# Graph layer with attention and experts: the attention terms of a step spread by 4 matmuls of 48 columns instead of 12 of 16

**Profiler page.** How to read it: one execution, slowest core, us unless ns; L and a number is a source line. 1 busy time by engine, 2 the same in 40 slices (tenths; PEclk the granted TensorE clock), 3 DMA queues, 4 the chain that set the end, 5 groups by cost and what they waited for, 6 DMA issues and landing times. The chain is left out here.

```text
span 3814.2 us, 65560 instructions
## 1 busy us (share of the span) xinstructions
PE 2844.5 (75%) x15687; PEld 1877.5 (49%) x15688; DVE 2230.5 (58%) x4646; ACT 1270.9 (33%) x2615; POOL 2336.4 (61%) x2161
## 2 busy tenths in 40 slices
PE   4888857988888888898766676777776325999940
PEld 2444423555545454455544454454554324888830
DVE  5999975666666656566555555555555961111148
ACT  2333314544454454544333333333333001222210
POOL 2777746766666666666777777777776582000046
PEclk9999977999998999999777777777777557999975
DMA  4000004544444444444444544444544035777734
GB/s 129 31 28 28 31 24 119 122 113 112 118 118 112 111 110 114 116 112 114 121 121 122 120 122 122 122 121 121 122 121 109 29 128 176 233 233 233 232 127 137
DMA packets 335330, 451.46 MB, mean 118 GB/s; under 512 B 113998, under 2 KB 247660, under 8 KB 335190
## 3 DMA queue, kind: packets, MB, share of 16 engines
q0 software_dynamic: 91088, 256.16, 25.5%
q1 hardware_dynamic: 172806, 128.68, 11.4%
q10 hardware_dynamic: 71328, 65.57, 6.9%
HBM read 395.09 MB, written 56.69 MB: 118 GB/s over the span
## 5 line engine op out<-in xcount | busy, mean ns | idle before, releaser
L920 POOL DMA_INDIRECT rows_g<-node_rows,idx x1568 | 1702.8, 1086 | 683.6 <-issue 468.0
L1142 PE MATMUL p_m<-msg,sel 128*128 128x264 f32 x3520 | 1176.5, 491 | 203.2 <-DVE msg L1112 203.2
L1142 PEld LDWEIGHTS p_m<-msg,sel 128*128 128x128 f32 x3520 | 808.2, 241 | 373.3 <-issue 216.7
L1112 DVE TENSOR_TENSOR msg<-rows_g,msg 128x1024 f32<-128x1024 f32 x440 | 538.0, 1223 | 209.9 <-ACT msg L1015 197.5
L1133 PEld LDWEIGHTS p_sp<-adm_parts,sel_t 128*128 128x128 bf16 x5304 | 209.0, 98 | 425.9 <-issue 405.1
L1037 DVE TENSOR_TENSOR sel<-iota_bf,dst_t 128x512 f32<-128x512 bf16 x441 | 304.7, 691 | 186.4 <-issue 159.1
L1015 ACT ACTIVATE msg<-lg 128x32 f32<-128x32 f32 x440 | 99.7, 227 | 861.3 <-DVE lg L1106 793.3
L1133 PE MATMUL p_sp<-adm_parts,sel_t 128*128 x5304 | 243.2, 172 | 180.1 <-DVE lg L1106 168.3
L964 ACT ACTIVATE apart<-dst_all,iota_neg 128x512 bf16<-128x512 bf16 x443 | 319.3, 721 | 160.3 <-issue 94.8
L980 ACT ACTIVATE qfeat<-p_scr 128x512 f32<-128x512 f32 x442 | 241.4, 597 | 320.8 <-PE p_scr L1159 249.1
L967 ACT ACTIVATE sel_t<-apart,ones 128x512 bf16<-128x512 bf16 x443 | 319.7, 722 | 30.4
(11 more groups left out here) (304 smaller groups left out, 3179.9 us busy)
## 6 DMA issues: line engine op xcount, KB each, us to landing
dst_all<-dst_bc ACTq DMA_DIRECT2D x444, 128.0 KB
wa<-in_L_ffn_w_dram SPq DMA_DIRECT2D x64, 512.0 KB, 3.9
wb<-in_L_ffn_w_dram SPq DMA_DIRECT2D x64, 512.0 KB, 5.1
rows_g<-node_rows,idx POOLq DMA_INDIRECT x1568
xs<-slot_x SPq DMA_DIRECT2D x64, 256.0 KB, 3.2
slot_y<-ysb POOLq DMA_DIRECT2D x64, 256.0 KB, 4.5
bb<-in_L_ffn_b_dram SPq DMA_DIRECT2D x64, 128.0 KB, 5.1
qs<-qn_dram ACTq DMA_DIRECT2D x14, 512.0 KB, 4.5
```

Source lines behind the costliest of these rows:

```text
L920: pool.indirect_dma_start(rows_g[:, j, u, :], None, node_rows, bass.IndirectOffsetOnAxis(ap=idx[j][:, u:u + 1], axis=0)).then_inc(gathered ...
L1112: dve.tensor_tensor(m4, g3[:, :, 0:D].rearrange("p u (h e) -> p u h e", h=H), msg[j % 2][:, :, D:ROW].unsqueeze(3).broadcast_to([P, TC, H, ...
L1142: mm = pe.matmul(p_m[j % 2][:, 0:ROW], sel[j][:, u, :], msg[j % 2][:, u, :], start=(u == 0), stop=(u == TC - 1))
```

**Starting point.**

| | before |
|---|---|
| time, median of 3 runs | 3817.04 us (3812.58 to 3821.25) |
| profiled execution | 3815.88 us, span 3814.2 us |
| TensorE matmul busy | 2844.5 us (75%) |
| VectorE busy | 2230.5 us (58%) |
| ScalarE busy | 1270.9 us (33%) |
| GpSimd busy | 2336.4 us (61%) |
| granted TensorE clock, mean | 0.831 of full speed |

**Task.**

```python
xw = (x @ W).reshape(N, H, C)
a_src = jnp.einsum('nhc,hc->nh', xw, att_src)
a_dst = jnp.einsum('nhc,hc->nh', xw, att_dst)
e = a_src[src] + a_dst[dst]
e = jax.nn.leaky_relu(e, NEG_SLOPE)
m = jax.ops.segment_max(e, dst, num_segments=N)
ex = jnp.exp(e - m[dst])
alpha = ex / (segment_sum(ex, dst)[dst] + EPS)
out = jax.ops.segment_sum(xw[src] * alpha[:, :, None], dst, num_segments=N)
...
# beside it: a linear-attention mixer over all nodes, then a layer norm, a gate and 16 experts
```

**Patch.** The three parts of a tile's terms are no longer accumulated in PSUM. One matmul of 48 columns for each tile writes the three products side by side, and VectorE adds them up with a reduction of PSUM (128 x 192 elements in, 64 out) into SBUF, from which the logits are then made. The wait for the spread comes ahead of the wait for the gathered chunk. To make room, an unused BF16 copy of the identity is dropped, a row of indices is cut from 128 to 16 elements, and `y_t` shares the buffers of `q_gram`.

```diff
-        iota_row = sb("iota_row", [P, P])
+        iota_row = sb("iota_row", [P, NEXP])
-        ident_bf = sb("ident_bf", [P, P], BF16)
...
+            ends = [sb(f"ends{i}", [P, TC, 2 * H], ctx=c) for i in range(2)]
...
-            y_t = [sb(f"y_t{i}", [P, GW], ctx=c) for i in range(2)]
+            y_t = q_gram
...
             def p_e(j):
-                return p_sp[j % 2][:, 0:TC * 2 * H]
+                return p_sp[j % 2][:, 0:TC * 3 * 2 * H]
...
                     select(s + 1, j1)
+                    dve.wait_ge(dst_spread, s + 1)
+                    dve.tensor_reduce(ends[j % 2][:], p_e(j).rearrange("p (u r a) -> p u a r", u=TC, r=3), AXX, ALU.add)
+                    dve.drain()
                     dve.wait_ge(chunks_in, need)
-                    dve.wait_ge(dst_spread, s + 1)
                     g3 = rows_g[:, bass.ds(slot, 1), :, :].rearrange("p a u f -> p (a u) f")
-                    pe3 = p_e(j).rearrange("p (u a) -> p u a", u=TC)
+                    pe3 = ends[j % 2]
...
                     for u in range(TC):
-                        for part in range(3):
-                            mm = pe.matmul(p_e(j)[:, u * 2 * H:(u + 1) * 2 * H], sel_t[j][:, u * P:(u + 1) * P],
-                                           adm_parts[:, bass.ds(b, 1), part, :].rearrange("p a f -> p (a f)"), start=(part == 0), stop=(part == 2))
+                        mm = pe.matmul(p_e(j)[:, u * 6 * H:(u + 1) * 6 * H], sel_t[j][:, u * P:(u + 1) * P],
+                                       adm_parts[:, bass.ds(b, 1), :, :].rearrange("p a r f -> p (a r f)"), start=True, stop=True)
                     mm.then_inc(dst_spread, 1)
```

More of the change, by code:

```diff
@@ L317, in _ @@
                 dve.wait_ge(iotas, 1)
-                dve.tensor_copy(iota_row[:], iota_i[:])
+                dve.tensor_copy(iota_row[:], iota_i[:, 0:NEXP])
                 dve.tensor_copy(iota_bf[:], iota_i[:])
@@ L322, in _ @@
                 dve.wait_ge(ident_ready, 1)
-                dve.tensor_copy(ident_bf[:], ident[:])
                 for half in range(2):
@@ L1391, in _ @@
                 dve.memset(zf[:], 0.0)
-                dve.tensor_scalar(offs[:], iota_row[:, 0:NEXP], float(EXP_TILES * SLOT_ROWS), None, ALU.mult)
+                dve.tensor_scalar(offs[:], iota_row[:], float(EXP_TILES * SLOT_ROWS), None, ALU.mult)
                 dve.drain()
@@ L1413, in choose @@
                         dve.tensor_tensor(oh[k][:, span, :], idf[:, span, k:k + 1].broadcast_to([P, TP, NEXP]),
-                                          iota_row[:, 0:NEXP].unsqueeze(1).broadcast_to([P, TP, NEXP]), ALU.is_equal)
+                                          iota_row[:].unsqueeze(1).broadcast_to([P, TP, NEXP]), ALU.is_equal)
                     dve.drain()
@@ L1456, in _ @@
                 dve.tensor_tensor(top_w[:, :, 1:2], top8[:, :, 1:2], top8[:, :, 0:1], ALU.subtract).then_inc(tops, 1)
-                dve.tensor_scalar(tf[:], iota_row[:, 0:NEXP], -float(EXP_TILES * SLOT_ROWS), None, ALU.mult)
+                dve.tensor_scalar(tf[:], iota_row[:], -float(EXP_TILES * SLOT_ROWS), None, ALU.mult)
                 dve.drain()
@@ L1472, in _ @@
                 dve.tensor_tensor(base[:], ends[:], tf[:], ALU.subtract)
-                dve.tensor_scalar(moved[:], iota_row[:, 0:NEXP], float(EXP_TILES), None, ALU.mult)
+                dve.tensor_scalar(moved[:], iota_row[:], float(EXP_TILES), None, ALU.mult)
                 dve.drain()
```

**Effect.** New time over old: 0.9813, so faster.

The changed kernel takes 3746.42 us (median of 8 runs, 3744.12 to 3751.16) against 3818.56 us before: a ratio of 0.9813, 95% interval 0.9802 to 0.9823, 72 us less. The forecast was 3782 us, 3755 to 3825. The profiled execution took 3752.88 us, with a span of 3751.2 us.

A forecast was written before the change was run, and what follows sets the result against it. TensorE was taken to bound the steps with queries, GpSimd's gathers the later ones. Matmuls save 42 us, the reduction costs 5, so 37 less, taken as 35 for TensorE's waits on ScalarE: 3782 us, range 3755 to 3825.

The forecast's parts named there:

- the steps with queries: Edge steps from about 600 to 1790 us, 209 steps: TensorE, busy 90%, is the only place where the change can gain.
- the later steps: Edge steps after the queries: GpSimd issues gathers with only fixed issue gaps between them, so their length should stay.
- The time of the matmuls: TensorE, steps with queries: four matmuls take 0.14 us instead of 0.34, 0.20 us less a step, 42 us over 209.
- the 5 us for the reduction: VectorE, steps with queries: 0.43 us with drain, on the path only the 12 times TensorE waits for messages.
- the feared loss by a lower one: Steps with queries: a lower granted clock could eat the gain, a hundredth of it being worth about 12 us.
- idle about 2 us a step: Later stretch: VectorE waits about 2 us a step for gathered rows, and the reduction comes ahead of that wait.
- The strongest way to slower: Query stretch: the loop VectorE, ScalarE, VectorE sets the pace in 129 steps, 0.43 us each, 3872 us; slower 0.15.

**Why the prediction was wrong: half of the gain came where none was forecast.**

The change took 72 us off (3818.56 to 3746.42 us; by the profiled spans 63 us), not 35. It has two causes of about equal size: TensorE makes the attention terms in less time, which shortened the steps with queries by 38 us, and VectorE's added reduction moved its message multiply against the gathers of GpSimd, which became 43 ns shorter each (1.118 to 1.075 us) and shortened the later steps by 34 us. The second is the main cause of the miss.

**The steps with queries: the sum came out, in part by luck.** The prediction said that TensorE sets the pace there, that four matmuls for twelve save 0.20 us a step or 42 us, that VectorE's reduction costs about 5 us of it, and took 35 us. The stretch went from 1171 to 1133 us, 38 less. The time of the matmuls was well estimated: they stand 0.19 us a step less ahead of the next weight load (0.28 to 0.09 us, medians). With the reduction in place the step from twelve matmuls to four measured 41 us, and the reduction put on top of twelve matmuls 3 us. Taken in the other order the terms are quite different: four matmuls without the reduction (two of the three parts left out of the sum) gave 78 us, and the reduction then cost 40 us (1094 us without, 1133 us with it). So the 5 us for the reduction hold only beside twelve matmuls. It also lengthens a step of VectorE that waits for nothing by 0.7 us (3.33 to 4.05), not by 0.43: the reduction itself takes 0.35 us as estimated, but the next operation now starts 0.35 us behind it. And the 78 us are about twice the matmuls' own 0.19 us in 205 steps, 39 us. Without the reduction the granted clock of the stretch was 0.96 instead of 0.92, which by the prediction's 12 us for a hundredth would be some 48 us, an estimate; no run separates the clock from the matmuls. In the changed kernel the clock was 0.93, so the feared loss by a lower one did not come.

**The later steps: this step failed.** The prediction read that GpSimd issues gathers there with only its fixed gaps between them, and concluded that the stretch should stay as long as it was. The first half is right: the stretch is 826 gathers times (their mean length + 0.305 us) in the kernel before, the changed one and all five experiments, to within two gathers (in that with the weights in PSUM, the gap is 0.308 us). The mistake was to take the length of a gather as given. It was 1.118 us on average where an undisturbed one takes 0.95; nearly all of the difference is time in which VectorE's message multiply held it. It became 1.075 us, which makes 35.5 us over the stretch, where 33.8 were measured. This is the main cause of the missed half. The prediction also took VectorE to be idle about 2 us a step there, waiting for rows, and so the reduction to be free. That is so in 151 of the 199 steps from 1780 to 2780 us; the other 48 wait for no chunk, and in these the reduction moved the multiply most.

**That the multiply holds the gathers is shown.** With one of its inputs moved to PSUM, at the same length of 1.22 us, it held none of the 216 gathers that started in it, the mean of all gathers fell to 0.97 us, and the later stretch from 1175 to 1052 us. The Trainium skill, "SBUF — State Buffer", section "Who interferes with whom", says that a VectorE instruction with two SBUF inputs contends with a GpSimd instruction that reads SBUF, and one with at most one such input, outside VectorE's 2-port modes, does not. The runs agree with that rule, if the gather counts as such a GpSimd instruction; it takes its indices from a tile in SBUF.

**That the reduction shortens the holds is shown, too, and that the start of the multiply decides.** With the reduction and twelve matmuls the later stretch was 1141 us, as in the changed kernel; with four matmuls and no reduction it was 1185 us. Both of these kernels keep the rearranged buffers and the earlier wait for the spread, so these have no part in it. The reduction moves the multiply from 1.01 us to 0.47 us after a gather's start in the steps that wait for no chunk, and the hold there from 0.84 to 0.31 us. It is a matter of phase and not of merit: done twice, the reduction moved it to 0.92 us, the hold to 0.76 us, and the stretch to 1186 us, longer than in the kernel before. So the 34 us are luck of this kernel's timing as much as a gain of the change.

**The strongest way to slower** had VectorE and ScalarE setting the pace in 129 steps with queries, at 0.43 us each, for 3872 us. On top of twelve matmuls the reduction cost 3 us, so it was not so there. Beside four matmuls it cost 40 us and a second one 67 us more, so the limit was not far.

**What stays open.** The phase could not be foretold when the steps that do wait for a chunk moved as well: with the reduction behind that wait I expected a later stretch 50 to 100 us longer, and it became 35 us shorter (1141 to 1105 us), while the steps with queries took 29 us more. Why the multiply settles at 0.46 us after a gather's start there, and why the steps with queries became longer, was not tried. Nor was a kernel that takes the weights from PSUM while it keeps the queries' three banks.

**What to carry to other kernels.**

When an engine is paced by its own instructions, look at the distribution of their lengths before taking them as fixed: one instruction that takes 0.95 us in most of its runs and 1.2 to 1.8 us in the others is being held, and an instruction of another engine that always ends the same time before it is the first suspect; moving one of its inputs to PSUM tested that here. Where VectorE operations on two SBUF tensors run beside gathers issued by GpSimd, any change of VectorE's time in a step, even one in its idle time, can lengthen or shorten the gathers; forecast with a band for that (here 1105 to 1186 us for the same 826 gathers with the same multiply), or take the coupling away by having one input in PSUM. Here the latter had a price: the later steps became 122 us shorter, but the steps with queries, which gave up a PSUM bank for it, 145 us longer.

**What the runs showed of the hardware that I had not expected.**

- A gather that starts during a multiply of two SBUF tensors ends 0.82 us after the multiply; its undisturbed length is 0.95 us. So it seems to do about 0.13 us of its work and then to stand until the multiply ends. In the six kernels with both inputs in SBUF, from 1780 to 2780 us, this holds for all 1156 gathers that start later than 0.05 us after the multiply's start and earlier than 0.13 us before its end, to within 0.02 us.
- The edge is sharp: the 19 gathers that start in the first 0.05 us of a multiply are not held at all (0.95 us), while one that starts at 0.06 us takes 1.98 us. This is why a shift of VectorE's step by a few tenths of a microsecond can take the hold from its largest value to none.
- The same multiply with one input in PSUM takes the same 1.22 us and holds nothing, while the 0.69 us comparison of two BF16 SBUF tensors still holds gathers (50 of the 785 from 1930 to 2930 us).
- A matmul of 48 columns in BF16 costs no more than one of 16: from the first matmul to the next other weight load, 12 of 16 columns take 0.28 us, 24 ns each, and 4 of 48 columns 0.09 us, 23 ns each, medians of some 200 steps.
